# First attention layer by pairs of heads: one scaling and one addition a pair, three PSUM banks, 12 of 16 key tiles split

## The chip, the cores and the metric

One Trainium2 chip, 8 cores. Each core computes one batch element of 2048 nodes and 256 features, on its own; there is no traffic between cores. The metric is the device time of the slowest core, in microseconds.

## The reference

Two layers on x (8, 2048, 256) with one adjacency (2048, 2048). What matters is the first:

```python
q, k, v = (x @ W.T + b) in 4 heads of 64          # layer 0
scores = clip(q . k / sqrt(64), -10, 10)           # chunks of 256 keys
scores = where(mask == 0, -10, scores)
attn = softmax(scores, axis=-1)                    # over each chunk of 256 keys alone
ctx = sum over chunks of attn @ v
out = layernorm(ctx @ Wo.T + bo + x) * gamma + beta
x = layernorm(x + out)
# layer 1: h = x @ W, e = leaky_relu(s1[i] + s2[j]) masked by adj,
# out = softmax(e) @ h,  x = layernorm(x + out)
```

The softmax is taken within each chunk, so each product of a head and a chunk has its own sum to divide by, and the eight divided results are added.

## The kernel before

A core works through a setup (weights, Q, K, V in 16-bit halves, first part of the adjacency), then the first layer's attention in NB = 4 blocks of 512 queries, then the second layer in 32 steps. A block has STEPS = 32 steps, one for each head and chunk of 256 keys (KT = 2 key tiles of 128), head by head: `h, j = s // CH, s % CH` with CH = 8. A step runs through five engines, each with its order written out by hand in its own `attend`:

- TensorE, `score` (L1170): four matmuls 128x512 into S[s % 2], keys as weights, so that scores stand transposed.
- VectorE, `clip` (L789): clips and masks in one operation, S and `limit` (the adjacency as a bound) to probs[s % 4].
- ScalarE, `exps` (L576): exp in place, f32.
- The rests. probs is f32. A key tile in SPLIT_TILES (9 of 16) is used as its upper 16 bits (`pbf`, a view) and a 16-bit rest, f32 value minus upper part. `rest` on VectorE (L796) makes it for tile 0 of chunks 0, 3, 6, `rest` on GpSimd (L432) for tile 1 of chunks 0, 1, 3, 4, 6, 7.
- TensorE, `pv`, LAG = 3 steps behind the score: for four query groups of 128 and the two tiles, either three 16-bit matmuls (L1196 to L1198) or one f32 matmul (L1200, two records) into O[s % 2]. Column DH of each group is the sum.
- VectorE, `recip` (L808) and `scale` (L823): one over the sums, and the product times it into one of OSB = 3 slots of osb (into ctxs for the first chunk of a head).
- GpSimd, `accumulate` (L426): ctxs += osb, at step s for the step LAG + 1 before.

Between the steps stand, by step number, the rest of the work. For the block before: `mix_T` and `mix_project` (transposed context times Wo; TensorE, with copies on ScalarE, L583, and VectorE, L847), additions of bo, beta, gamma and x on GpSimd (L442, L447, L286, L292), both normalisations (L829, L836, L610, GpSimd's `rstd` L414, L416), and `x1T`, the transposed x1 for layer two (L1228, L588, L876). For the block after: `transpose_adj` (L1116) in ADJ_STEPS, 8 transposes of 16-bit tiles into one of two banks of C, read by ScalarE's `make_limit` (L553). In block 2 GpSimd's queue also issues the last adjacency loads (L403). ScalarE's `make_mask` (L602) prepares layer two. Bank pairs: S four, O two, C two, all eight banks of PSUM. In layer two GpSimd makes the same kind of rest over 1,024 elements (`g_rest`, L242).

## Time and profile before

| what | us |
|---|---|
| median of three runs (lowest, highest) | 567.23 (565.07, 613.31) |
| profiled execution, its time | 565.58 |
| its span on the slowest core | 563.8 |
| attention of layer one, four blocks | 79.4 to 386.5 |

The 40-slice view of the page: attention fills slices 6 to 27, the second layer's steps the last nine. "Busy" is the time in which an engine had an instruction in work; a matmul's end is modelled, so TensorE's pace is read from starts. An idle time is put down to what released the engine.

### The profile page before, as it was taken

The numbers are of one execution on the slowest core, as the hardware profiler recorded it, in microseconds if no ns is written. First come the engines' busy times: TensorE is split into PE (matmuls) and PEld (weight loads), VectorE is DVE, ScalarE is ACT, GpSimd is POOL, SyncE is SP. The second block draws the span as 40 slices with busy tenths as digits, with TensorE's granted clock in tenths as the row PEclk, the third lists the DMA queues.
The fourth block names the chain that finished last, engine by engine and source line by source line (L and its number), as shares of the span: only waits on it lengthen the run. The fifth ranks groups of instructions, "written<-read, shape, count | busy, mean of one in ns | idle before, by whom it ended". The sixth has DMA issues, their size and how long they took to land.

```text
span 563.8 us, 11938 instructions; the slowest of 8 cores (558.6 to 563.8 us)
## 1 busy us (share of the span) xinstructions
PE 486.8 (86%) x4808; PEld 371.5 (66%) x4808; DVE 451.5 (80%) x810; ACT 362.2 (64%) x449; POOL 328.3 (58%) x356
## 2 busy tenths in 40 slices
PE   3549979899999999899799999988445999999994
PEld 2325547688887887678577787767321677777783
DVE  1333889999999999999999999998879679884523
ACT  2316765487567987487676686663446686969760
POOL 3240127577688796887885788967201454656560
PEclk9778999999999999999999999999765799999998
DMA  7999930010000002500502000020000000000102
GB/s 150 132 177 193 165 80 2 4 36 2 2 1 3 1 3 76 76 2 3 75 2 76 1 3 1 1 76 2 39 0 0 2 1 1 20 19 2 38 1 74
DMA packets 19414, 21.73 MB, mean 39 GB/s; under 512 B 1440, under 2 KB 17824, under 8 KB 19360
## 3 DMA queue, kind: packets, MB, share of 16 engines
q0 software_dynamic: 7488, 8.39, 10.6%
q1 hardware_dynamic: 11872, 12.59, 8.2%
q8 instruction: 38, 0.62, 0.5%
q14 instruction: 16, 0.13, 0.1%
HBM read 23.07 MB, written 2.10 MB: 45 GB/s over the span
## 4 chain that ended last, share of the span: by engine, by line
PE 47%; DVE 27%; issue 8%; ACT 7%; DMA 6%; POOL 4%; POOLq 0%; ACTq 0%; DVEq 0%
DVE probs L789 10%; PE S L1170 8%; PE O L1200 7%; DMA limit<-adj 6%; PE S L1290 5%; PE S L1289 5%; PE S L1291 5%; PE S L1124 4%; DVE prest L796 4%; DVE osb L823 3%; PE O L1267 3%; PE O L1269 3%; ACT probs L576 3%; PE C L1124 2%; DVE Q L764 2%
## 5 line engine op out<-in xcount | busy, mean ns | idle before, releaser
L576 ACT ACTIVATE probs<-probs,lift 128x1024 f32<-128x1024 f32 x128 | 146.6, 1147 | 92.9 <-DVE probs L789 91.9
L789 DVE SCALAR_TENSOR_TENSOR probs<-S,limit 128x1024 f32<-128x1024 f32 x128 | 155.3, 1215 | 6.7 <-PE S L1170 6.2
L432 POOL TENSOR_TENSOR prest<-probs 128x512 f16<-128x512 f32 x96 | 104.7, 1091 | 60.8 <-ACT probs L576 60.5
L1170 PE MATMUL S<-Q,K 128*128 128x512 f16 x512 | 131.4, 379 | 5.0 <-DVE probs L789 2.3
L1200 PEld LDWEIGHTS O<-V,probs 128*128 128x128 f32 x896 | 123.0, 191 | 15.1 <-POOL prest L432 4.6
L1200 PE MATMUL O<-V,probs 128*128 128x65 f32 x896 | 126.3, 275 | 2.1 <-POOL prest L432 1.3
L426 POOL TENSOR_TENSOR ctxs<-ctxs,osb 128x256 f32<-128x256 f32 x112 | 90.5, 808 | 7.7 <-DVE osb L823 5.1
L1196 PE MATMUL O<-V,probs 128*128 128x65 f16 x576 | 76.9, 193 | 6.5 <-DVE osb L823 5.3
L1197 PE MATMUL O<-V,probs 128*128 128x64 f16 x576 | 77.4, 194 | 0.0
L1198 PE MATMUL O<-V,prest 128*128 128x65 f16 x576 | 76.5, 192 | 0.0
L1196 PEld LDWEIGHTS O<-V,probs 128*128 128x128 bf16 x576 | 64.8, 115 | 14.1 <-DVE prest L796 4.4
L1291 PE MATMUL S<-V,prest 128*128 128x257 f16 x256 | 70.2, 274 | 0.0
L1170 PEld LDWEIGHTS S<-Q,K 128*128 128x128 f16 x512 | 44.5, 99 | 38.4 <-DVE probs L789 3.5
L242 POOL TENSOR_TENSOR prest<-probs 128x1024 f16<-128x1024 f32 x16 | 30.3, 1893 | 54.2 <-ACT probs L678 54.2
L1197 PEld LDWEIGHTS O<-V,probs 128*128 128x128 bf16 x576 | 54.0, 97 | 4.6
L796 DVE TENSOR_TENSOR prest<-probs 128x512 f16<-128x512 f32 x48 | 55.1, 1148 | 1.8 <-ACT probs L576 1.8
L1198 PEld LDWEIGHTS O<-V,prest 128*128 128x128 f16 x576 | 54.3, 99 | 0.0
L823 DVE TENSOR_TENSOR osb<-O,rz 128x256 f32<-128x256 f32 x112 | 47.5, 425 | 3.9
L242 POOL TENSOR_TENSOR prest<-K 128x1024 f16<-128x1024 f32 x16 | 30.3, 1893 | 26.1 <-ACT K L678 26.1
L553 ACT ACTIVATE limit<-C,floor 128x1024 bf16<-128x1024 bf16 x32 | 34.7, 1098 | 11.6 <-PE C L1116 11.5
L1290 PE MATMUL S<-V,probs 128*128 128x256 f16 x128 | 36.0, 281 | 0.0
L602 ACT ACTIVATE limit<-limit,floor 128x1024 bf16<-128x1024 bf16 x32 | 35.9, 1135 | 0.0
(152 smaller groups left out, 918.2 us busy)
## 6 DMA issues: line engine op xcount, KB each, us to landing
limit<-adj POOLq DMA_DIRECT2D x12, 512.0 KB, 28.1
xin<-x SPq DMA_DIRECT2D x6, 512.0 KB, 5.1
K<-K SPq DMA_DIRECT2D x8, 256.0 KB, 5.0
Q<-x1t SPq DMA_DIRECT2D x4, 512.0 KB, 3.2
out<-x1t SPq DMA_DIRECT2D x3, 512.0 KB, 2.9
x1t<-x SPq DMA_DIRECT2D x2, 512.0 KB, 19.2
Q<-adj POOLq DMA_DIRECT2D x4, 256.0 KB, 6.2
WTh<-adj POOLq DMA_DIRECT2D x2, 256.0 KB, 4.0
```

Of the source, the lines that this page charges most:

```text
L426: pool.tensor_tensor(dst, dst, osb[:, t % OSB, :, :], ALU.add).then_inc(summed, 1)
L432: pool.tensor_tensor(prest[:, rest_slot(s, 1), :], probs[:, s % 4, 1, :], pbf[:, s % 4, 1, :], ALU.subtract).then_inc(pool_rest_made, 1)
L576: act.activation(probs[:, s % 4, :, :], probs[:, s % 4, :, :], ACT.Exp, scale=1.0 / SC, bias=lift[:, 0:1]).then_inc(exped, 1)
L789: dve.scalar_tensor_tensor(probs[:, s % 4, :, :], S[:, s % 2, :, :], -CLIP, limit[:, j * KT:(j + 1) * KT, blk(n)], ALU.max, ALU.min).then_ ...
L796: dve.tensor_tensor(prest[:, rest_slot(s, 0), :], probs[:, s % 4, 0, :], pbf[:, s % 4, 0, :], ALU.subtract).then_inc(rest_made, 1)
L823: dve.tensor_tensor(dst, o_step(t)[0], rz[:, t % 2, :].unsqueeze(2).to_broadcast([P, NT, DH]), ALU.mult).then_inc(o_scaled, 1)
L1170: last = pe.matmul(S[:, s % 2, i, :], lhsT=K[:, h, m * P:(m + 1) * P], rhs=Q[:, n, h, :], start=r == 0, stop=r == 1)
L1196: pe.matmul(o, lhsT=hi, rhs=Vp[:, m, 0, h, :], start=i == 0, stop=False)
L1197: pe.matmul(o[:, 0:DH], lhsT=hi, rhs=Vp[:, m, 1, h, 0:DH], start=False, stop=False)
L1198: last = pe.matmul(o, lhsT=rest, rhs=Vp[:, m, 0, h, :], start=False, stop=i == KT - 1)
L1200: last = pe.matmul(o, lhsT=probs[:, s % 4, i, cols], rhs=V[:, m, h * DV:(h + 1) * DV], start=i == 0, stop=i == KT - 1)
L1291: last = pe.matmul(acc[:, 0:F + 1], lhsT=lo, rhs=Vg[:, m, 0, 0:F + 1], start=False, stop=end)
```

## The change

Steps now go by pairs of heads. Sixteen steps cover two heads and eight chunks: two steps for each chunk, one a head; the order of the two heads alternates from pair to pair, `head(t)`. A pair p of steps has two products, in two neighbouring banks of a four-bank tensor R (O is its first two banks, C its last two): banks 0 and 1 for even p, 1 and 2 for odd p (its first step writes bank 2). `recip` and `scale` run once a pair, over 8 sums and 2x4x64 elements, at even steps; `accumulate` once a pair, 512 elements, at odd steps. OSB is 2. What had both banks of C in attention has bank D = C[:, 1] alone: transposes of the adjacency of blocks 1 to 3, `mix_T`, `mix_project` two groups at a time, and `x1T` in two halves (steps 28 and 31).

SPLIT_TILES has 12 tiles. GpSimd rests both tiles of chunks 0, 2, 4, 6 in one instruction and tile 1 of chunks 1, 3, 5; VectorE tile 1 of chunk 7. `mix_T(n, 0)` moves from step 2 of the next block to step 23 of its own. Adjacency steps move from 15 to 18 and 22 to 25 to 13 to 16 and 18 to 21, GpSimd's late loads from steps 16 to 19 to 14 to 17. The masks spread to other steps. Layer two is as before.

```diff
-    DVE_REST = (0, 3, 6)
-    POOL_REST = (0, 1, 3, 4, 6, 7)
-    SPLIT_TILES = sorted([KT * j for j in DVE_REST] + [KT * j + 1 for j in POOL_REST])
-    OSB = 3
+    DVE_REST = {7: (1, 2)}
+    POOL_REST = {0: (0, 2), 1: (1, 2), 2: (0, 2), 3: (1, 2), 4: (0, 2), 5: (1, 2), 6: (0, 2)}
+    SPLIT_TILES = sorted(KT * j + i for r in (DVE_REST, POOL_REST) for j in r for i in range(*r[j]))
+    OSB = 2
...
-        O = ctx.enter_context(nc.psum_tensor("O", [P, 2, BLK], F32))
-        C = ctx.enter_context(nc.psum_tensor("C", [P, 2, BLK], F32))
+        R = ctx.enter_context(nc.psum_tensor("R", [P, 4, BLK], F32))
+        O, C = R[:, 0:2, :], R[:, 2:4, :]
+        D = C[:, 1, :]
...
+        def lim_tile(n, u):
+            return Cb[:, u % 2 if n == 0 else 1, :]
+        def chunk(t):
+            return t % (2 * CH) // 2
+        def bank(t):
+            return ((0, 1), (2, 1))[t // 2 % 2][t % 2]
+        def head(t):
+            return t % STEPS // (2 * CH) * 2 + (t % 2 + t // 2) % 2
+        def pair_banks(p):
+            return R[:, p % 2:p % 2 + 2, :]
...
-        ADJ_STEPS = (15, 16, 17, 18, 22, 23, 24, 25)
-        MASK_STEPS = (5, 7, 8, 9, 10, 12, 13, 20)
+        ADJ_STEPS = (13, 14, 15, 16, 18, 19, 20, 21)
+        MASK_STEPS = (2, 4, 8, 10, 12, 22, 26, 30)
...
+            def accumulate(p):
+                g = p // CH % 2
+                dst = ctxs[:, :, g * P:(g + 1) * P]
+                if p % CH > 0:
+                    pool.wait_ge(o_scaled, p + 1)
+                    pool.wait_ge(summed, adds(p) + AHEAD)
+                    pool.tensor_tensor(dst, dst, osb[:, p % OSB, :, :], ALU.add).then_inc(summed, 1)
+            def rest(t):
+                if chunk(t) in POOL_REST:
+                    i = slice(*POOL_REST[chunk(t)])
+                    pool.wait_ge(exped, t + 1)
+                    pool.tensor_tensor(prest[:, t % 4, i, :], probs[:, t % 4, i, :], pbf[:, t % 4, i, :],
+                                       ALU.subtract).then_inc(pool_rest_made, 1)
...
+                    t = n * STEPS + s
+                    if t >= 1:
+                        rest(t - 1)
+                    if t >= LAG + 2 and t % 2 == 1:
+                        accumulate((t - LAG - 2) // 2)
...
+            def recip(p):
+                sums = pair_banks(p)[:, :, 0:NT * DV].rearrange("p b (t d) -> p b t d", t=NT)[:, :, :, DH]
+                dve.wait_ge(pv_done, 2 * p + 2 + AHEAD)
+                dve.reciprocal(rz[:, p % 2, :, :], sums).then_inc(rz_made, 1)
+            def scale(p):
+                n, g = p // (2 * CH), p // CH % 2
+                dve.wait_ge(rz_made, p + 1)
+                if p % CH > 0:
+                    dst = osb[:, p % OSB, :, :]
+                    dve.wait_ge(summed, adds(max(p - OSB + 1, 0)) + AHEAD)
+                else:
+                    dst = ctxs[:, :, g * P:(g + 1) * P]
+                    if n > 0:
+                        dve.wait_ge(cT_psum, n * 2 - 1 + g + AHEAD)
+                o = pair_banks(p)[:, :, 0:NT * DV].rearrange("p b (t d) -> p b t d", t=NT)[:, :, :, 0:DH]
+                dve.tensor_tensor(dst.rearrange("p t (b d) -> p b t d", b=2), o,
+                                  rz[:, p % 2, :, :].unsqueeze(3).to_broadcast([P, 2, NT, DH]),
+                                  ALU.mult).then_inc(o_scaled, 1)
...
+                    if t > LAG and t % 2 == 0:
+                        recip((t - LAG - 1) // 2)
+                        scale((t - LAG - 1) // 2)
...
-                if u >= 2:
-                    pe.wait_ge(lim_made, n * 2 * NT + u - 1)
+                if n > 0:
+                    pe.wait_ge(lim_made, n * 2 * NT + u)
+                elif u >= 2:
+                    pe.wait_ge(lim_made, u - 1)
...
-                if not head:
-                    pe.wait_ge(o_scaled, t - 1)
+                if t > 2:
+                    pe.wait_ge(o_scaled, t // 2 - 1 + t % 2)
...
+                        o = R[:, bank(t), q * DV:(q + 1) * DV]
...
-            def x1T(n):
+            def x1T(n, h):
...
-            pe_mix = {2: lambda n: mix_T(n, 0), 5: lambda n: mix_T(n, 1),
+            pe_mix = {5: lambda n: mix_T(n, 1),
                       8: lambda n: mix_project(n, 0), 9: lambda n: mix_project(n, 1),
-                      10: lambda n: mix_project(n, 2), 11: lambda n: mix_project(n, 3),
-                      29: x1T}
+                      11: lambda n: [mix_project(n, t) for t in (2, 3)],
+                      28: lambda n: x1T(n, 0), 31: lambda n: x1T(n, 1)}
```

## Rows read from the trace of the kernel before

**Rows 1.** Cores' view: median span and granted clock of each die.

```profile
die 0 (median of its cores): 560.1 us, clock 0.943
die 1 (median of its cores): 560.4 us, clock 0.940
```

**Rows 2.** By stretch: start:end, length; PE, PEld, DVE, ACT, POOL busy; PEclk, DMA share, GB/s.

```profile
79.40:155.30 75.90, 72.53 (x857) 56.77 (x858) 73.59 (x121) 47.25 (x43) 51.37 (x57) 1.00 0.06 15
155.30:228.10 72.80, 72.06 (x869) 58.50 (x867) 68.15 (x129) 56.15 (x58) 60.07 (x65) 1.00 0.05 16
228.10:308.60 80.50, 73.41 (x862) 58.76 (x860) 76.95 (x129) 57.59 (x59) 62.67 (x71) 1.00 0.23 41
308.60:386.50 77.90, 74.04 (x871) 58.78 (x869) 73.69 (x138) 50.33 (x52) 63.25 (x68) 1.00 0.05 15
```

**Rows 3.** Chain that ended last, 120 to 130 us (start, us, what).

```profile
124.53 0.86 PE S L1170 x4
125.39 1.73 PE O L1200 x16
```

**Rows 4.** TensorE's timeline: first and last of 24 starts of a split step.

```profile
200.53 0.19 PE L1196 MATMUL O<-V,probs 128*128 128x65 f16 x1
...
201.22 0.19 PE L1198 MATMUL O<-V,prest 128*128 128x65 f16 x1
```

**Rows 5.** Costliest groups by line (busy, mean ns | idle before).

```profile
L789 DVE SCALAR_TENSOR_TENSOR probs<-S,limit 128x1024 f32<-128x1024 f32 x128 | 155.3, 1215 | 6.7 <-PE S L1170 6.2
L576 ACT ACTIVATE probs<-probs,lift 128x1024 f32<-128x1024 f32 x128 | 146.6, 1147 | 92.9 <-DVE probs L789 91.9
...
L432 POOL TENSOR_TENSOR prest<-probs 128x512 f16<-128x512 f32 x96 | 104.7, 1091 | 60.8 <-ACT probs L576 60.5
L426 POOL TENSOR_TENSOR ctxs<-ctxs,osb 128x256 f32<-128x256 f32 x112 | 90.5, 808 | 7.7 <-DVE osb L823 5.1
...
L796 DVE TENSOR_TENSOR prest<-probs 128x512 f16<-128x512 f32 x48 | 55.1, 1148 | 1.8 <-ACT probs L576 1.8
...
L823 DVE TENSOR_TENSOR osb<-O,rz 128x256 f32<-128x256 f32 x112 | 47.5, 425 | 3.9
...
L553 ACT ACTIVATE limit<-C,floor 128x1024 bf16<-128x1024 bf16 x32 | 34.7, 1098 | 11.6 <-PE C L1116 11.5
...
L242 POOL TENSOR_TENSOR prest<-probs 128x1024 f16<-128x1024 f32 x16 | 30.3, 1893 | 54.2 <-ACT probs L678 54.2
...
L808 DVE RECIPROCAL rz<-O 128x4 f32<-128x4 f32 x128 | 22.1, 173 | 1.9 <-PE O L1198 1.2 <-PE O L1200 0.7
```

**Rows 6.** Who waited for whom, 76 to 380 us (us in total, times, longest).

```profile
ACT probs L576 <- DVE probs L789: 91.9, 91, 4.4
POOL prest L432 <- ACT probs L576: 57.7, 41, 9.5
```

**Rows 7.** Timelines of GpSimd and VectorE: rests and additions, undisturbed and met.

```profile
81.87 2.69 POOL L432 TENSOR_TENSOR prest<-probs 128x512 f16<-128x512 f32 x2 [9.46 <-ACT probs L576]
...
244.37 0.69 DVE L796 TENSOR_TENSOR prest<-probs 128x512 f16<-128x512 f32 x1
...
248.60 1.04 POOL L432 TENSOR_TENSOR prest<-probs 128x512 f16<-128x512 f32 x1 [0.27 <-ACT probs L576]
249.60 1.18 POOL L426 TENSOR_TENSOR ctxs<-ctxs,osb 128x256 f32<-128x256 f32 x1
...
251.74 0.72 POOL L426 TENSOR_TENSOR ctxs<-ctxs,osb 128x256 f32<-128x256 f32 x1
...
282.49 1.27 POOL L292 TENSOR_TENSOR r<-r,xin 128x512 f32<-128x512 f32 x1
```

**Rows 8.** DMA issues: late adjacency loads, last column us to landing; a VectorE rest beside one.

```profile
Q<-adj POOLq DMA_DIRECT2D x4, 256.0 KB, 6.2
...
276.44 4.73 DVE L796 TENSOR_TENSOR prest<-probs 128x512 f16<-128x512 f32 x1 [0.89 <-ACT probs L576]
```

**Rows 9.** By stretch, columns as in rows 2: what follows attention.

```profile
380.00:432.00 52.00, 28.90 (x220) 21.59 (x218) 43.65 (x95) 23.38 (x57) 13.81 (x18) 0.75 0.03 13
```

More of the change, by code:

```diff
@@ L516, in _ @@
                 attend(n, False)
[L517 to L520 removed]
+            rest(TB - 1)
+            for p in range(TB // 2 - 2, TB // 2):
+                accumulate(p)
             for s in sorted(pool_mix):
@@ L628, in attend @@
                         make_limit(n + 1, ADJ_STEPS.index(s))
-                    if s == 30 and not first:
-                        x1T_value(n - 1)
+                    if s in (29, 31) and not first:
+                        x1T_value(n - 1, (s - 29) // 2)
             def leaky(k):
@@ L709, in _ @@
             normalise(1, NB - 1, 0, x1t)
-            x1T_value(NB - 1)
+            for h in range(2):
+                x1T_value(NB - 1, h)
             read_h(NB - 1)
@@ L1075, in _ @@
                 run_max(0, m)
-            x1T_rest(NB - 1)
+            for h in range(2):
+                x1T_rest(NB - 1, h)
             for m in range(7, early):
@@ L1241, in attend @@
                         pe.wait_ge(k_split, NB + AHEAD)
-                    score(n, s, head=first and s < 2)
+                    score(n, s, no_wait=first and s < 2)
                     if first and s == LAG:
@@ L1246, in attend @@
                     if s >= LAG:
-                        pv(n, s - LAG, head=first and s < LAG + 2)
+                        pv(n, s - LAG)
                     elif not first:
```

202 lines of the change are left out of this document (89 added, 113 removed).

## The prediction

> **What bounds the kernel now.** I read the clocks of the cores first: the two dies stand level [rows 1], so one core can stand for all. The changed code is the first layer's attention, four blocks of 32 steps, so next come the busy times by block [rows 2]. Summed over the four blocks they cover 307.1 us of the 563.8 us span: TensorE busy 292.0, VectorE 292.4, ScalarE 211.3, GpSimd 237.4. Two engines are both at 95% and take turns. TensorE's share is a modelled one, so I price it by start times. A step is one head by 256 keys. Its four score matmuls take 0.86 us (x4 in the chain, [rows 3]). A key tile that is not split (f32) costs 1.73 us for 16 instructions, which are 8 tile-and-query groups, so 0.216 us a group [rows 3]. A split tile has three 16-bit matmuls in a group; 24 of them start from 200.53 to 201.22, one every 0.030 us, 0.09 us a group [rows 4]. With 9 of 16 tiles split, one head's eight steps are 8 x 0.86 + 9 x 4 x 0.09 + 7 x 4 x 0.216 = 16.2 us, 2.02 a step, 64.7 a block. Adjacency transposes and output projection bring block 1 to about 72, and it took 72.8. VectorE's row sum is 8 x (1.215 + 0.173 + 0.425) + 3 x 1.148 = 17.9 us for eight steps [rows 5], much the same. The waits agree: ScalarE waits 91.9 us for the clip and GpSimd 57.7 us for the exponentials, so both have room [rows 6]; VectorE's clips and TensorE's matmuls wait little (the clip 6.7 us in all, [rows 5]).
>
> **The change part by part.** TensorE: 12 of 16 tiles split instead of 9. Three tiles times four groups move from 0.216 to 0.09 us: 1.5 us a head and block, 24 us over sixteen. The new attention floor is 8 x 0.86 + 12 x 4 x 0.09 + 4 x 4 x 0.216 = 14.7 us for eight steps. Blocks fall from 72.5, 72.1, 73.4 and 74.0 to about 66 to 68, 268 in all.
>
> VectorE: 48 rests become 16, at 1.148 us each minus 36.7 us. 128 reciprocals and 128 scalings become 64 of each with twice the width. No wide pair is shown. For the scaling the bounds are 0.425 (as now) and 0.85 (two old ones); I take 0.69, an undisturbed rest of 512 elements on VectorE [rows 7]. For the reciprocal I take 0.18, between 0.173 and 0.35. This gives minus 22.1 + 11.5 and minus 54.4 + 44.2, about 20 us less. VectorE comes to 292 - 57 = 235 us. It drops out as the bound, and splitting the transposed x1 copies into halves costs it only a few tenths.
>
> GpSimd: this is the price. Its rests were 96 of 512 elements, 104.7 us [rows 5]. Now chunks 0, 2, 4 and 6 rest both tiles in one instruction and 1, 3 and 5 one tile: 64 of 1,024 elements and 48 of 512. The wide one is shown by the second layer, 1.893 us [rows 5]; the narrow one is 1.04 when nobody disturbs it [rows 7]. 121.2 + 49.9 = 171.1 us, 66.4 more. The additions go from 112 of 256 elements (90.5 us) to 56 of 512. Not shown: bounds 1.04 (a rest of 512) and 1.62 (two old additions); I take 1.27, the residual addition, the same shape and type [rows 7]. 71.1 us, 19.4 less. An addition or rest that meets a VectorE rest takes 0.45 longer (1.18 against 0.72, [rows 7]); 16 meetings at most, 7.2 us, while those of today are in the old means. GpSimd's sum is 237.4 + 66.4 - 19.4 + 7.2 = 291.6 us, against 268 on TensorE and 235 on VectorE. So GpSimd takes the bound over, only 15 us under the present 307.1.
>
> The same 512-element rest takes 1.04 us on GpSimd and 0.69 on VectorE [rows 7], 1.5 times. The Trainium skill, GPSIMD Engine Reference, section 4.1 (Engine selection), speaks against the change: it gives elementwise work of two inputs to VectorE and calls GpSimd about twice as slow. GpSimd's tile-rests go from 96 to 176; by that factor (an estimate) the 80 new ones would cost 80 x 0.69 x 2 = 110 us and not 66, and the stage would grow by some 40 us. The trace's own durations stand, so the sum above is kept.
>
> Idle time of GpSimd has to be added. Its first rest starts at 81.9 [rows 7], 2.5 us after the stage began; its last rest is two steps before the end, so about 4 us follow it. Chunk 7 gives it no rest, and there it can lack exponentials: the path from a score to the next rest is 0.86 + 1.2 + 1.15 us and TensorE must first finish the products before; walked from the last rest of chunk 6, GpSimd has its queued rest and two additions for 4.3 us and the next exponential is ready after 4.2. I take 0.5 us for each of 8 rounds, 4 us (bounds 0 and the rival below).
>
> New waits. (a) Adjacency transposes of blocks 1 to 3 have one PSUM bank instead of two, so each waits until ScalarE has read the one before. Behind it on TensorE are the next scores. The loop is score 0.86, clip 1.22, exp 1.15, limit 1.10 [rows 5], transposes about 0.5: 4.9 us for two steps, 2.45 a step on 8 steps of three blocks. Against 2.1 that is 8.4 us if nothing hides it; GpSimd is behind in steps 18 to 21 anyway, where its y additions stand, so I take 1 us. (b) The pair's second step waits for the scaling of the pair before. TensorE has 2.4 us between, VectorE needs 0.18 + 0.69 and perhaps a rest: nothing, up to 0.5 us where a rest falls in. (c) Two osb slots instead of three: the scaling waits for the addition two pairs back, with VectorE's next clip behind it; GpSimd may lag three steps, and TensorE's own wait for the rest holds it at two. Nothing. (d) The output projection uses one bank too, with a wait for the mix read in step 11, at most 0.5 us a block, hidden under GpSimd. (e) The transposed x1 in halves in steps 28 and 31: TensorE waited for the normalising in step 29 before, now in 28 and 31; the same, in GpSimd's cover. (f) The four late adjacency loads go from steps 16 to 19 on GpSimd's queue to 14 to 17, and their transposes from 22 to 25 to 18 to 21: four steps (8.8 us) for a landing of 6.2 us [rows 8], hidden with 2 us to spare. A VectorE rest that meets these issues is held for up to 4.73 us [rows 8] (the longest of three), and block 2 takes 80.5 us where block 1 takes 72.8 [rows 2]. It can happen again, as chunk 7's rests stand at the same steps, but VectorE now has about 15 us of room in a block, so I charge 0; uncovered, up to 8 us. (g) mix_T(3,0) leaves the tail: 0.6 us less.
>
> Sum: 291.6 + 2.5 + 4 + 4 + 1 = 303.1 us against 307.1, minus 4.0, and minus 0.6 in the tail. The profiled execution took 565.6 us (span 563.8 and 1.8 around it), so 561.0; it lies 1.6 under the median of 567.2, so I predict 563 us as a median, 0.8% faster. A difference of about 2% can be told from none.
>
> **The rivals.** First, GpSimd is never short of work: 291.6 + 6.5 = 298.1, about 9.6 less in all, 557.6 us. With additions of 1.04 us instead of 1.27 a further 12.9 goes, down to 545, still above TensorE's floor. For it: 57.7 us of GpSimd's waiting is there to fill. Against it: additions as cheap as a rest are not shown, and both engines that bound now reach 95%, not 98.
>
> Second, slower. The work is uneven by pair of steps and only three steps of look-ahead even it out. A pair with both tiles split costs GpSimd 2 x 1.89 + 1.27 = 5.05 us and TensorE 3.16; one with one tile 3.35 against 4.16; chunk 7 1.27 against 4.16. Averages 30.25 against 29.3 per sixteen steps. If each pair cost the larger of the two it would be 4 x 5.05 + 4 x 4.16 = 36.8, 6.6 more, 53 us over eight rounds. Half of that, 26 us, gives 324.5, plus 17.4, so 584 us. It decides when the unevenness costs about 20 us in place of the 4 in my sum, so when less than two thirds of it is evened out. For it: GpSimd's mix work comes in bursts (four operations of 1.27 in steps 17 to 21). Against it: the hand walk above, and two equal engines today lose only 15 us.
>
> Third, the clock. It is 1.00 in all four blocks, where TensorE is busy 91 to 99% [rows 2]; behind them, with TensorE 56% busy, it is 0.75 [rows 9]. At 268 of 303 us busy (88%) it should hold. If a tenth of the stage fell to 1.2 GHz, TensorE's 27 us would be 54 and about 25 of it would show: 588 us. The Trainium skill, TensorE: Matmul & The Clock Gate, part 1 (What's actually happening), has throttled as the default and activity as what lifts it, which speaks the same way and bears only on this rival.
>
> Fourth, the change does not do what it says: the adj loop and the stalls of (f) both show, 8.4 + 8, which eats the gain and gives about 575 us.
>
> **How the numbers follow.** Forecast 0.50, GpSimd always fed 0.15, uneven work 0.20, clock 0.04, loop and stalls 0.11. Faster by over 2% means under 555.9: most of the cheap-addition part of the first rival and the forecast's lower edge, 0.13. Slower by over 2% (over 578.6): the second and third rival for the most part, 0.19. Within 2%: 0.68. The range 552 to 580 leaves out about 0.08 below and 0.12 above.
>
> **What would show it.** Right: GpSimd busy 285 to 295 us in the stage with idle under 15; VectorE at 230 to 240; ScalarE's wait for the clip still large, VectorE now waiting for scores, and TensorE waiting for GpSimd's rests; additions at 1.27, wide rests at 1.89, wide scalings at 0.69. Wrong: GpSimd idle over 30 us in the stage (second rival), transposes waiting for the limit over 5 us (fourth), a clock under 1.00 in a block (third), or wide additions near 1.04.

## The result, and the profile after

The changed kernel took 584.41 us (median of four runs, 583.97 to 586.95); the kernel before, run beside it, 566.63. The ratio is 1.033 [1.030, 1.036]: slower by 3.3%, where 563 us was forecast. 584 lies outside the range of 552 to 580. The profiled execution took 586.95 us (span 585.2). In some executions, whatever the kernel, the cores of one die show a lower granted clock and take some per cent longer; the ratios and all times from here on leave these out, which makes the kernel before 566.03.

The first view to read again is the cores' one. The dies stand level, as in [rows 1], but the granted clock is a little lower.

```profile
die 0 (median of its cores): 579.2 us, clock 0.927
die 1 (median of its cores): 577.5 us, clock 0.932
```

Then the stretches of the four blocks, for [rows 2] (columns as there; the stretches here begin at the blocks' own starts).

```profile
79.20:154.00 74.80, 65.83 (x851) 48.77 (x852) 61.28 (x76) 45.76 (x42) 59.80 (x46) 0.95 0.06 16
154.00:235.10 81.10, 71.34 (x935) 54.56 (x932) 63.08 (x93) 56.98 (x59) 73.61 (x57) 0.98 0.05 15
235.10:321.00 85.90, 74.25 (x941) 56.72 (x938) 65.19 (x93) 57.96 (x61) 75.08 (x61) 0.94 0.20 38
321.00:408.90 87.90, 75.63 (x937) 57.57 (x934) 65.56 (x99) 51.40 (x54) 73.62 (x55) 0.92 0.04 14
sum 329.70, PE 287.05 PEld 217.62 DVE 255.10 ACT 212.09 POOL 282.12; mean PE 71.76 PEld 54.41 DVE 63.78 ACT 53.02 POOL 70.53
```

The reader should see two things. GpSimd is now busy for 282.1 us, below the 291.6 that the sum gave it, so its load was not underestimated. But the stage lasts 329.7 us: GpSimd stands idle for 329.7 - 282.1 = 47.6 us, where my sum allowed about 11.5. And no engine fills its place; the stage has no engine at 95% any more. Block 0 kept its length, and blocks 1 to 3, which have the mix, the normalising and the adjacency between their steps, grew.

By unit the sizes are these (groups by line with shapes apart, over the whole span: busy us, mean ns | idle before), for [rows 5].

```profile
L461 POOL TENSOR_TENSOR prest<-probs 128x1024 f16<-128x1024 f32 x64 | 121.0, 1895 | 28.6 <-ACT probs L601 28.4
...
L454 POOL TENSOR_TENSOR ctxs<-ctxs,osb 128x512 f32<-128x512 f32 x56 | 72.8, 1300 | 13.5 <-DVE osb L846 13.4
...
L461 POOL TENSOR_TENSOR prest<-probs 128x512 f16<-128x512 f32 x48 | 50.1, 1044 | 4.4 <-ACT probs L601 4.3
...
L846 DVE TENSOR_TENSOR osb<-R,rz 128x512 f32<-128x512 f32 x56 | 38.7, 692 | 1.9
...
L831 DVE RECIPROCAL rz<-R 128x8 f32<-128x8 f32 x64 | 12.9, 201 | 10.1 <-PE R L1231 9.1
...
L824 DVE TENSOR_TENSOR prest<-probs 128x512 f16<-128x512 f32 x16 | 12.5, 779 | 0.6 <-ACT probs L601 0.6
...
L866 DVE SCALAR_TENSOR_TENSOR nmr<-mv,rs 128x4 f32<-128x4 f32 x12 | 11.6, 966 | 7.0 <-POOL rs L445 7.0
...
L761 DVE TENSOR_TENSOR xin<-x1t,cTl 128x256 f32<-128x256 f32 x4 | 5.1, 1335 | 0.0
```

Wide rest 1.895 (forecast 1.89), narrow rest 1.04 (1.04), addition 1.30 (1.27), wide scaling 0.692 (0.69), wide reciprocal 0.20 (0.18). The last two rows are new to the argument. L866 makes the shift of a normalisation, four elements a partition; the kernel before took 0.39 us for one on average, this one 0.97 (on core 3 within attention 0.62 and 1.78). L761 makes products for the second layer's weights in block 0: 1.34 us each, 0.55 before.

Who waited for whom, 76 to 400 us (us in all, times, longest), for [rows 6]:

```profile
ACT probs L601 <- DVE probs L816: 111.0, 94, 6.0
DVE probs L816 <- PE S L1201: 57.3, 49, 3.7
POOL prest L461 <- ACT probs L601: 32.7, 20, 7.6
...
PE R L1229 <- POOL prest L461: 11.7, 9, 2.3
PE R L1147 <- ACT limit L578: 11.2, 12, 3.5
...
PE R L1269 <- ACT x1t L635: 7.2, 3, 2.4
```

VectorE's clip now waits 57.3 us for scores (6.2 before), so VectorE is out of the way, as forecast. TensorE waits, above all in three places: for GpSimd's rests (11.7), for ScalarE's limit behind the adjacency transposes (L1147, 11.2), and for the normalised x1 ahead of its transposes (L1269, 7.2 in three waits, one a block). These are waits in which nobody makes up lost time.

The third of them is worth reading from the timeline, for the same eight microseconds occur in blocks 1, 2 and 3. Start, us, engine, line, and in brackets the idle time before it:

```profile
382.39 1.28 POOL L454 TENSOR_TENSOR ctxs<-ctxs,osb 128x512 f32<-128x512 f32 x1
...
383.95 1.04 POOL L445 TENSOR_TENSOR rs<-rs,mhalf 128x4 f32<-128x4 f32 x1
...
384.96 2.89 POOL L461 TENSOR_TENSOR prest<-probs 128x1024 f16<-128x1024 f32 x2
385.02 1.85 DVE L866 SCALAR_TENSOR_TENSOR nmr<-mv,rs 128x4 f32<-128x4 f32 x1 [1.45 <-POOL rs L445]
386.80 2.34 DVE L816 SCALAR_TENSOR_TENSOR probs<-S,limit 128x1024 f32<-128x1024 f32 x2
...
386.91 0.21 PE L1229 MATMUL R<-V,probs 128*128 128x65 f16 x1 [1.86 <-POOL prest L461]
...
388.04 1.15 ACT L601 ACTIVATE probs<-probs,lift 128x1024 f32<-128x1024 f32 x1 [3.23 <-DVE probs L816]
...
389.10 1.07 ACT L635 ACTIVATE x1t<-r,nmr,rs 128x256 f32<-128x256 f32 x2
...
390.22 1.12 PE L1269 MATMUL R<-ident,x1t 128*128 128x128 f32 x4 [2.41 <-ACT x1t L635]
...
391.13 1.91 PE L1201 MATMUL S<-Q,K 128*128 128x512 f16 x4
...
393.08 1.23 DVE L816 SCALAR_TENSOR_TENSOR probs<-S,limit 128x1024 f32<-128x1024 f32 x1 [3.11 <-PE S L1201]
```

VectorE first waits 1.45 us for GpSimd's power (L445), which stood behind a wide rest and an addition. Then its shift of four elements, at 0.16 us in other places, starts 0.06 us after a rest of 1,024 elements (the first, 1.89 us long, of the two in that line) and ends when that rest ends, after 1.85 us. ScalarE waits 3.23 us for the clip behind it, and the x1 normalising stands behind that exponential. TensorE starves first for the rest and then for x1. The next score then takes 1.91 us for its four matmuls where 1.02 is usual. That is the granted clock, seen in 3-us windows (columns as in rows 2):

```profile
385.00:388.00 3.00, 0.96 (x25) 0.79 (x24) 2.98 (x3) 0.00 (x0) 3.00 (x3) 1.00 0.00 0
388.00:391.00 3.00, 0.78 (x4) 0.78 (x5) 1.94 (x4) 2.96 (x4) 2.12 (x2) 0.64 0.00 0
391.00:394.00 3.00, 3.00 (x17) 2.03 (x15) 0.92 (x1) 1.19 (x3) 2.71 (x2) 0.50 0.28 101
394.00:397.00 3.00, 3.00 (x19) 2.08 (x17) 0.31 (x1) 1.63 (x2) 1.84 (x2) 0.50 0.83 254
397.00:400.00 3.00, 3.00 (x25) 2.63 (x24) 1.75 (x3) 1.53 (x2) 0.46 (x1) 0.66 0.00 0
```

TensorE had been busy for 0.96 and 0.78 us of two stretches of 3, and the clock fell from 2.4 to 1.2 GHz (1.00 to 0.50) for most of the next 9 us. In block 0 the same happens behind L761 (timeline):

```profile
99.17 1.27 POOL L454 TENSOR_TENSOR ctxs<-ctxs,osb 128x512 f32<-128x512 f32 x1
...
100.38 5.11 DVE L761 TENSOR_TENSOR xin<-x1t,cTl 128x256 f32<-128x256 f32 x4
...
100.41 3.07 POOL L461 TENSOR_TENSOR prest<-probs 128x1024 f16<-128x1024 f32 x2
103.44 1.44 POOL L454 TENSOR_TENSOR ctxs<-ctxs,osb 128x512 f32<-128x512 f32 x1
...
106.66 2.28 ACT L601 ACTIVATE probs<-probs,lift 128x1024 f32<-128x1024 f32 x2 [6.00 <-DVE probs L816]
...
106.77 1.86 PE L1201 MATMUL S<-Q,K 128*128 128x512 f16 x4 [3.49 <-DVE probs L816]
```

Four products of 0.55 us take 5.11 us beside a wide rest, a narrow one (the two in one line) and the addition behind them, and the next scores run at 1.2 GHz (1.86 us).

The Trainium skill, GPSIMD Engine Reference, section 8 (Key points), says that GpSimd shares its SBUF interfaces with VectorE and contends with VectorE's instructions that have two SBUF inputs. The trace agrees: L866, L761 and the rest L824 have two SBUF inputs and are held, that is, last longer than they do alone. The clip (L816) and the scaling (L846) read one of theirs from PSUM, and kept 1.218 and 0.692 us beside all these wide rests.

### The profile page after: what moved, and what is told of

It is laid out like the page before. It is cut to its first block, busy times and chain, and to the rows that moved or that the text cites. A ratio compares the mean times of both kernels' runs of the same rounds, so it can differ in the third digit from the quotient of the medians.

```text
span 585.2 us, 12072 instructions; the slowest of 8 cores (575.1 to 585.2 us)
## 1 busy us (share of the span) xinstructions
PE 481.2 (82%) x5000; PEld 355.9 (61%) x5000; DVE 413.8 (71%) x654; ACT 362.7 (62%) x453; POOL 376.6 (64%) x325
## 4 chain that ended last, share of the span: by engine, by line
PE 39%; POOL 24%; DVE 16%; issue 8%; DMA 6%; ACT 6%; POOLq 0%; ACTq 0%; DVEq 0%
POOL prest L461 12%; DMA limit<-adj 6%; POOL ctxs L454 6%; PE S L1201 5%; PE S L1334 5%; PE S L1333 5%; PE S L1335 5%; PE R L1233 4%; DVE probs L816 4%; PE S L1155 4%; PE R L1311 3%; PE R L1313 3%; ACT probs L601 2%; DVE nmr L866 2%; DVE Q L791 2%
## 5 line engine op out<-in xcount | busy, mean ns | idle before, releaser
L816 DVE SCALAR_TENSOR_TENSOR probs<-S,limit 128x1024 f32<-128x1024 f32 x128 | 154.9, 1218 | 57.6 <-PE S L1201 57.3
L461 POOL TENSOR_TENSOR prest<-probs 128x1024 f16<-128x1024 f32 (+1 forms) x112 | 170.1, 1530 | 33.0 <-ACT probs L601 32.7
L1229 PE MATMUL R<-V,probs 128*128 128x65 f16 x768 | 104.0, 195 | 15.1 <-POOL prest L461 11.7
L1229 PEld LDWEIGHTS R<-V,probs 128*128 128x128 bf16 x768 | 88.4, 118 | 30.8 <-POOL prest L461 15.5
L1230 PE MATMUL R<-V,probs 128*128 128x64 f16 x768 | 104.2, 196 | 0.0
L1231 PE MATMUL R<-V,prest 128*128 128x65 f16 x768 | 103.1, 193 | 0.0
L1233 PE MATMUL R<-V,probs 128*128 128x65 f32 x512 | 93.5, 291 | 4.5 <-POOL prest L461 2.9
L1233 PEld LDWEIGHTS R<-V,probs 128*128 128x128 f32 x512 | 86.8, 202 | 16.7 <-POOL prest L461 5.4
L454 POOL TENSOR_TENSOR ctxs<-ctxs,osb 128x512 f32<-128x512 f32 x56 | 72.8, 1300 | 13.5 <-DVE osb L846 13.4
L1230 PEld LDWEIGHTS R<-V,probs 128*128 128x128 bf16 x768 | 73.0, 99 | 4.6
L1231 PEld LDWEIGHTS R<-V,prest 128*128 128x128 f16 x768 | 73.2, 100 | 0.0
L939 DVE SCALAR_TENSOR_TENSOR R<-limit,s,R 128x512 f32<-128x512 bf16 x56 | 42.2, 753 | 2.0
L846 DVE TENSOR_TENSOR osb<-R,rz 128x512 f32<-128x512 f32 x56 | 38.7, 692 | 1.9
```

What stands on the lines that cost most here:

```text
L454: pool.tensor_tensor(dst, dst, osb[:, p % OSB, :, :], ALU.add).then_inc(summed, 1)
L461: pool.tensor_tensor(prest[:, t % 4, i, :], probs[:, t % 4, i, :], pbf[:, t % 4, i, :], ALU.subtract).then_inc(pool_rest_made, 1)
L816: dve.scalar_tensor_tensor(probs[:, s % 4, :, :], S[:, s % 2, :, :], -CLIP, limit[:, j * KT:(j + 1) * KT, blk(n)], ALU.max, ALU.min).then_ ...
L1229: pe.matmul(o, lhsT=hi, rhs=Vp[:, m, 0, h, :], start=i == 0, stop=False)
L1230: pe.matmul(o[:, 0:DH], lhsT=hi, rhs=Vp[:, m, 1, h, 0:DH], start=False, stop=False)
L1231: last = pe.matmul(o, lhsT=rest, rhs=Vp[:, m, 0, h, :], start=False, stop=i == KT - 1)
```

## The experiments

The stage before attention ends between 70 and 79 us, core by core and whatever the kernel, so beside the whole time I read the **attention length** from each profile: from the first clip's start to the last scaling's start, median of the eight cores. What follows attention is 177 us in either kernel, so the whole loss lies in attention, 19.5 us (the whole times differ by 18.4, as the start of attention moves). Each ratio is against the kernel before as it ran beside that experiment; its medians lay between 564.4 and 566.0 us.

| kernel | attention us | time us | ratio to before |
|---|---|---|---|
| before | 308.1 | 566.0 | 1 |
| after | 327.6 | 584.4 | 1.033 [1.030, 1.036] |
| e1 shift on GpSimd | 315.0 | 573.3 | 1.014 [1.012, 1.017] |
| e2 filled wait | 320.7 | 578.6 | 1.024 [1.021, 1.026] |
| e3 pairs, nine tiles | 325.4 | 580.3, 581.1 | |
| e4 heads, twelve tiles | 331.9 | 588.9 | 1.041 [1.038, 1.045] |
| e5 e1 and W1 later | 311.4 | 569.3, 571.9 | |
| e6 e1 without the loop | 312.2 | 570.0 | 1.008 [1.007, 1.010] |
| e7 wide rests halved | 329.6 | 587.0 | 1.038 [1.034, 1.043] |
| e8 narrow rests, twelve tiles | 329.1 | 585.6 | 1.036 [1.034, 1.037] |
| e9 e5 with ten tiles | 304.6 | 561.8, 561.9 | |
| e10 e5, VectorE takes a share | 317.9 | 578.2 | 1.023 [1.013, 1.033] |
| e11 e5 without the loop | 307.3 | 565.6 | 1.001 [0.998, 1.005] |
| e12 before, shift on GpSimd | 300.8 | 557.7 | 0.986 [0.980, 0.992] |
| e13 nine tiles, VectorE rests | 321.8 | 581.0, 583.0 | |
| e14 nine tiles, GpSimd rests | 313.6 | 571.3 | 1.012 [1.010, 1.015] |
| e15 e9 without the loop | 297.3 | 554.0, 554.4 | 0.982 [0.979, 0.985] |
| e16 before, one bank | 311.1 | 570.5 | 1.012 [1.006, 1.017] |
| e17 e9, loop spaced | 309.8 | 568.5 | 1.007 [1.004, 1.009] |

The times are medians; where two stand, they are the only two.

### e1: the shift of the normalising made by GpSimd

```diff
+                if kind < 2:
+                    pool.wait_ge(ln_rstd[kind], g + 1)
+                    pool.tensor_scalar(nmrp[:, :], mv[:, :, 0], -1.0, None, ALU.mult).then_inc(ln_neg, 1)
+                    pool.wait_ge(ln_neg, 2 * g + kind + 1)
+                    pool.tensor_tensor(nmr[:, :], nmrp[:, :], rs[:, 1, :], ALU.mult).then_inc(ln_shift[kind], 1)
...
-                       16: lambda g: shifts(0, g),
-                       26: lambda g: shifts(1, g)}
...
-                if s in (16, 26):
...
+                if s in (14, 24):
```

Behind attention, the last block's normalising moves with it, from steps 16 and 26 to 14 and 24.

> The mean's shift (nmr) of both normalisations in layer one is made by GpSimd right behind its rstd, and VectorE's two shift operations a block are gone. Theory A (a chain: VectorE is held in step 26 for 3.2 us, 1.45 waiting for rstd and 1.85 behind a wide GpSimd rest; the clip, the exponential and the normalising come late, TensorE waits 2.4 us for x1T in step 28 and then runs 9 us at 1.2 GHz): the wait of 2.4 us shrinks below 1, the clock stays at 1.00 behind steps 28 of blocks 1 to 3, time falls by 8 to 15 us, to 570 to 576. Theory B (GpSimd's load, unevenly spread, is what counts, and it gets about 0.7 us more here): time within 3 us of the changed kernel's 584.

573.3 us, 11.1 less than after, and attention 12.6 less. On GpSimd the two operations take 0.24 and 0.20 us. The wait for x1t is gone from the list. The clock is hardly better (mean over 80 to 380 us 0.96 to 0.98 by core, after 0.95 to 0.97). The clock behind step 28, which theory A had at 1.00, still falls there, though for a shorter time (core 3: 3 to 4 us in each of the three blocks, in after 3 to 10), and it falls in other places too. So the chain of VectorE's held shift is real and was the largest single piece, but not all.

### e2: TensorE kept at work in that wait

```diff
+    FILL = 10
...
+            def fill(n):
+                pe.wait_ge(cT_split, (n + 1) * 2 + 1)
+                for i in range(FILL):
+                    pe.matmul(D, lhsT=K1[:, 0, 0:P], rhs=K1[:, 0, 0:BLK], start=True, stop=True)
...
+                if h == 0 and n < NB - 1:
+                    fill(n)
```

> Ten matmuls of 512 columns into bank D, which nobody reads, stand ahead of TensorE's wait for x1T in step 28 (2.2 us of work in a wait of 2.4). Nothing else moves. Theory C (the lowered clock behind that wait costs by itself): clock 1.00 in the 9 us behind it in blocks 1 to 3, time 8 to 12 us lower, 572 to 576. Theory B (TensorE at half clock is hidden behind GpSimd): the clock stays up but time changes by under 3 us. If the clock falls all the same, the wait for the rest in step 27 was enough to lower it.

5.8 us less, and attention 6.9 less. In block 2 the fall was avoided:

```profile
307.43 0.65 PE L1278 MATMUL R<-ident,x1t 128*128 128x128 f32 x4 [0.26 <-ACT x1t L636]
307.92 1.03 PE L1202 MATMUL S<-Q,K 128*128 128x512 f16 x4
```

The mean clock over 80 to 380 us rose only to 0.96 to 0.98, as it still falls elsewhere. The gain lies between the 8 to 12 us of theory C and the under 3 of theory B. The wait itself is filled and not shortened: in both kernels the first x1 transposes start 5.20 to 5.21 us after VectorE's shift, on every core and in each of the three blocks (390.22 against 385.02 above). What changed is the way from there to the second half of them, 6.63 us on every core where after needs 8.0 to 10.9. So most of the 6.9 us is what the lowered clock behind this one wait costs, as far as a run with ten more matmuls in the queue can show it.

### e3 and e4: one half of the change each

e3 has the pairs and the banks, with the nine split tiles of before; e4 is the kernel before with twelve split tiles and nothing else.

```diff
e3, against after
-    DVE_REST = {7: (1, 2)}
+    DVE_REST = {0: (0, 1), 3: (0, 1), 6: (0, 1)}
-    POOL_REST = {0: (0, 2), 1: (1, 2), 2: (0, 2), 3: (1, 2), 4: (0, 2), 5: (1, 2), 6: (0, 2)}
+    POOL_REST = {j: (1, 2) for j in (0, 1, 3, 4, 6, 7)}
e4, against before
-    DVE_REST = (0, 3, 6)
-    POOL_REST = (0, 1, 3, 4, 6, 7)
+    DVE_REST = (0, 2, 4, 6)
+    POOL_REST = (0, 1, 2, 3, 4, 5, 6, 7)
```

> The changed kernel (pairs, three banks) with the nine split tiles and the distribution of before: VectorE rests tile 0 of chunks 0, 3, 6, GpSimd tile 1 of chunks 0, 1, 3, 4, 6, 7, no wide rest. GpSimd falls by 70 us to about 212, TensorE rises by 24 us. Theory B: the load and the width of the rests are the loss, so this runs at 560 to 568, TensorE-bound. Rival D (the pair structure itself, one bank for the rest of the work and fewer steps of slack, is the loss): 575 to 585.

> The kernel before, head by head, with the same twelve split tiles: VectorE rests tile 0 of chunks 0, 2, 4, 6, GpSimd tile 1 of all eight, none wide. TensorE's floor falls by 24 us, GpSimd has 33 us more (270), VectorE 18 us more (310 in attention). Theory: VectorE is the bound here and the time is 578 to 590, so that more split tiles without pairs bring nothing either; if instead TensorE had been the only bound of before, 550 to 560.

e3 was the surprise: 580.3 us with GpSimd lightly loaded. From its list of waits:

```profile
POOL prest L461 <- ACT probs L601: 100.3, 59, 9.5
...
PE R L1147 <- ACT limit L578: 9.2, 11, 2.2
...
PE R L1269 <- ACT x1t L635: 5.1, 3, 1.8
```

GpSimd waits 100 us for exponentials, so its load can't be what makes this kernel slow; the theory that all the loss comes from GpSimd's work fell here. The waits of TensorE for the limit and x1t are nearly those of after. e4 came as expected, 588.9. Over before, attention grew by 17.3 us in e3, by 23.8 in e4, and by 19.5 in the kernel that has both: the halves don't add up, so each holds a loss of its own that the other hides or replaces.

### e5 and e6: the other two waits, one at a time, on e1

e5 moves the products for the second layer's weights (L761) from the steps of wide rests to steps 15 to 18. e6 takes away TensorE's wait for the limit; ScalarE makes the limit of blocks 1 to 3 from K1 instead of from the transposed adjacency, and so no longer waits for those transposes either; what e6 gains is an upper bound for TensorE's side alone.

```diff
e5
-            dve_w1 = {10: w1_products, 13: w1_columns, 17: w1_rest}
+            dve_w1 = {15: w1_products, 16: w1_columns, 18: w1_rest}
e6
-                if n > 0:
-                    pe.wait_ge(lim_made, n * 2 * NT + u)
-                elif u >= 2:
+                if n == 0 and u >= 2:
```

> The first experiment's kernel, and the two W1 operations of block 0 moved from VectorE's steps 10 and 13 to 15 and 16, where chunk 7 leaves GpSimd without rests (the third from 17 to 18, ScalarE's from 15 to 17). Theory A (VectorE's operations with two SBUF inputs are held until the running GpSimd instruction ends, and a hold long enough halves TensorE's clock behind it): the four products take about 2 us instead of 5.1, TensorE's wait of 3.5 us and the 7 us at half clock behind it go, time falls by 4 to 8 us from 573.9 to 566 to 570. If holds don't matter beyond step 26: under 2 us.

> The first experiment's kernel with the dependency of the one-bank loop taken out for blocks 1 to 3: TensorE makes the same transposes but doesn't wait for ScalarE, and ScalarE's limit reads as many elements from a constant SBUF tile (so adjacency of those blocks is left out and all their keys count as masked). Work and instructions stay. Theory: the single bank costs what TensorE waits there, 8.5 us in e1, and its effect on the clock: 8 to 12 us less, 562 to 566. Theory B (GpSimd is behind anyway, so this wait is covered): under 3 us.

Attention is 3.6 and 2.8 us shorter than in e1; both are real (every core of either run is shorter than every core of e1) and small. e5's gain is a little under the least that was expected of it, and e6 is a miss for the theory behind it: 3.3 us of time where 8 to 12 were told, next to theory B's under 3.

### e7 and e8: the width of the rests

```diff
e7: each wide rest as two of 512
-                    pool.tensor_tensor(prest[:, t % 4, i, :], probs[:, t % 4, i, :], pbf[:, t % 4, i, :],
-                                       ALU.subtract).then_inc(pool_rest_made, 1)
+                    for i in range(*POOL_REST[chunk(t)]):
+                        last = pool.tensor_tensor(prest[:, t % 4, i, :], ...)
+                    last.then_inc(pool_rest_made, 1)
e8: twelve tiles, no wide rest
+    DVE_REST = {j: (0, 1) for j in (0, 2, 4, 6)}
+    POOL_REST = {j: (1, 2) for j in range(8)}
```

> The changed kernel with each rest of 1,024 elements on GpSimd as two of 512 (1.00 + 1.04 us from start to end instead of 1.89): 64 instructions and about 10 us more work for GpSimd, but a VectorE operation that has to wait for a GpSimd instruction waits 1.04 us at most instead of 1.89. Theory A (the length of a hold counts): 575 to 583. Theory B (GpSimd's load counts): 588 to 594.

> The changed kernel, the same twelve tiles, all rests narrow: VectorE tile 0 of chunks 0, 2, 4, 6, GpSimd tile 1 of all eight. GpSimd 38 us less (about 244), VectorE 48 rests more (about 300 with what they wait for each other). Compared with the same distribution head by head (589.5): theory A and the sum of loads: pairs save VectorE 20 us, so 572 to 582. If the pair structure loses by itself (one bank, pair-wise scaling): 588 to 598.

Both came out between or beside the numbers of the theories. e7, 587.0 us, is 2.6 us slower than after, with runs that overlap (584.65 to 589.84 against 583.97 to 586.95): 64 more starts on GpSimd are paid, and if shorter holds give VectorE anything, it is no more than these take. Its clock is lower too (0.91 to 0.93 by core over the whole run, after 0.92 to 0.94). Its time decides nothing, but its trace shows what sets a hold. The shift ahead of the x1 transposes, 1.85 us long in blocks 1 to 3 of after, takes 0.99 to 1.00 us in all three blocks and on all eight cores, the length of the rest of 512 that now runs beside it (core 3, block 2):

```profile
303.07 2.03 POOL L461 TENSOR_TENSOR prest<-probs 128x512 f16<-128x512 f32 x2
303.12 1.00 DVE L867 SCALAR_TENSOR_TENSOR nmr<-mv,rs 128x4 f32<-128x4 f32 x1 [1.09 <-POOL rs L445]
```

In e8 GpSimd has an even load of one narrow rest a step and VectorE has 64 rests instead of 16; 585.6, no better than after. An even load alone brings nothing if VectorE pays for it.

### e9 and e10: two ways to unload GpSimd

From e5, GpSimd rests only tile 1 of chunks 2 and 6. In e9 tile 0 of these is then not split (ten tiles in all); in e10 VectorE rests it (still twelve).

```diff
e9
-    POOL_REST = {0: (0, 2), 1: (1, 2), 2: (0, 2), 3: (1, 2), 4: (0, 2), 5: (1, 2), 6: (0, 2)}
+    POOL_REST = {0: (0, 2), 1: (1, 2), 2: (1, 2), 3: (1, 2), 4: (0, 2), 5: (1, 2), 6: (1, 2)}
e10, the same and
-    DVE_REST = {7: (1, 2)}
+    DVE_REST = {2: (0, 1), 6: (0, 1), 7: (1, 2)}
```

> Experiment 5's kernel (shift on GpSimd, W1 operations moved) with ten split tiles instead of twelve: GpSimd rests only tile 1 of chunks 2 and 6, so 32 wide rests become narrow. GpSimd 27 us less (about 265), TensorE 16 us more (about 276 at full clock). Theory B (what is left above the kernel before is GpSimd's load): 556 to 563, GpSimd waits of TensorE (11.6 us in e5) under 4. Theory: TensorE's own work counts as much now: 568 or more.

> Experiment 5's kernel, still twelve tiles, but tile 0 of chunks 2 and 6 is rested by VectorE and not by GpSimd: GpSimd 27 us less, VectorE 32 rests more (22 us undisturbed, up to 40 with holds), TensorE as in e5. Theory B: 558 to 566, as VectorE has room (251 of 321 us busy). Theory A (VectorE's operations with two SBUF inputs are what holds up the chain): 570 to 578.

Both take 32 x (1.895 - 1.045) = 27 us from GpSimd. e9 gains 6.8 us of attention, although its two tiles fewer give TensorE 2 x 4 x 16 x (0.216 - 0.09) = 16 us more ([rows 3, 4]); with 561.8 and 561.9 us (no interval) it is the first version on this frame below before. TensorE's waits for GpSimd's rests fell from 11.6 to 7.9 us, not under 4 as expected. e10 loses 6.5; theory B had it at 558 to 566, as VectorE seemed to have room. The groups of rests in e10 show what VectorE pays:

```profile
L468 POOL TENSOR_TENSOR prest<-probs 128x512 f16<-128x512 f32 x80 | 88.8, 1118 | 14.0 <-ACT probs L608 13.7
...
L831 DVE TENSOR_TENSOR prest<-probs 128x512 f16<-128x512 f32 x48 | 48.4, 1008 | 0.6 <-ACT probs L608 0.6
```

A VectorE rest costs 1.01 us on average and not the 0.69 of an undisturbed one, and GpSimd's narrow rest rises from 1.047 in e9 to 1.118.

### e11, e15, e16, e17: the adjacency loop

e11 is e5 with e6's edit; e15 is e9 with it. e16 gives the kernel before one bank for the transposes of blocks 1 to 3. e17 is e9 with the eight adjacency steps spread.

```diff
e16, against before
-            Cb[:, u % 2, :]
+            Cb[:, u % 2 if n == 0 else 1, :]
-                if u >= 2:
-                    pe.wait_ge(lim_made, n * 2 * NT + u - 1)
+                if n > 0:
+                    pe.wait_ge(lim_made, n * 2 * NT + u)
+                elif u >= 2:
+                    pe.wait_ge(lim_made, u - 1)
e17, against e9
-        ADJ_STEPS = (13, 14, 15, 16, 18, 19, 20, 21)
+        ADJ_STEPS = (12, 13, 15, 16, 18, 19, 21, 22)
```

> Shift on GpSimd, W1 moved, and the one-bank dependency taken out as in experiment 6 (adjacency of blocks 1 to 3 left out). If the three causes add up (10.5, 3.3 and 3.6 us of the 18): 565 to 568. If they cover each other: 569 to 571.

> Experiment 9 (ten tiles) with the one-bank dependency out as in experiment 6 (adjacency of blocks 1 to 3 left out). TensorE waits 6.8 us for the limit in e9. If the single bank costs what TensorE waits: attention 6 us shorter, 298 to 300, 555 to 558. If it is covered: within 2 us of experiment 9.

> The kernel before with one thing of the change: the adjacency transposes of blocks 1 to 3 use one bank and each waits for the limit before it, steps as they were. The loop of 4.9 us for two steps against the 4.2 to 4.3 that these steps take now, 8 steps in three blocks: attention 4 to 9 us longer, 570 to 575. If covered by VectorE's load: under 2 us.

> Experiment 9 (pairs, ten tiles, shift on GpSimd, W1 moved) with the adjacency steps in four pairs with gaps, 12, 13, 15, 16, 18, 19, 21, 22, in place of two runs of four. If the loop from transpose to transpose is the cost: TensorE's wait for the limit falls from 6.8 to under 4 us and attention from 304.6 to 299 to 302, 557 to 560. If the dependency as such costs: within 1.5 us of experiment 9.

e11 is the sum of the three repairs: attention 327.6 - 12.6 (e1) - 3.6 (e5) - 2.8 (e6) = 308.6 expected, 307.3 measured, so they add. In e15 the loop is worth 7.3 us; that it hides less where GpSimd has less to do is my reading, and not tested further. In e16 the bank alone costs the kernel before 3.0 us of attention, less than the 4 to 9 expected, though the cores spread more (309.5 to 317.2 us, before 306.8 to 309.9) and the time of the slowest one grows by 6. The wait appears in its list where there was none of note:

```profile
PE C L1118 <- ACT limit L553: 6.1, 8, 1.7
```

e17 was a miss. The wait for the limit fell from 6.8 (e9) to 4.5 us (not under 4), but attention is 5.2 longer; with a transposition at step 12 a new wait came, for VectorE's read of the mix that uses the same bank:

```profile
PE R L1153 <- DVE r L884: 4.1, 2, 2.0
```

Spreading the steps in this way doesn't pay for the single bank, since transposes and mix share it.

### e12: e1's edit alone, on the kernel before

> The kernel before with nothing but the shift on GpSimd. There VectorE's shift of step 26 takes 0.8 us and holds nobody long. Theory A (the hold is made by the wide rests and the late rstd of the change): within 2 us of 566. If the move is a gain of its own, which has nothing to do with the change: 556 to 561.

The theory had it within 2 us of before, and it was faster: 557.7 us, 0.986 [0.980, 0.992]. Attention is 7.3 us shorter. The VectorE rests of block 2 between 262 and 283 us show where half of it is. First before (its slowest core; it is 4.72 us in core 0 too), then e12 (its slowest core; 2.57 and 0.69 in core 3):

```profile
268.40 2.12 DVE L796 TENSOR_TENSOR prest<-probs 128x512 f16<-128x512 f32 x1
...
276.44 4.73 DVE L796 TENSOR_TENSOR prest<-probs 128x512 f16<-128x512 f32 x1 [0.89 <-ACT probs L576]
276.74 0.59 POOL L403 DMA_DIRECT2D Q<-adj  x1
```

```profile
265.58 2.58 DVE L803 TENSOR_TENSOR prest<-probs 128x512 f16<-128x512 f32 x1
...
274.02 0.59 POOL L405 DMA_DIRECT2D Q<-adj  x1
274.08 0.69 DVE L803 TENSOR_TENSOR prest<-probs 128x512 f16<-128x512 f32 x1 [0.88 <-ACT probs L583]
```

The second of them is no longer held, though it still runs beside the last adjacency issue. Before, it started 0.30 us ahead of that issue, under a GpSimd addition, and ended only at 281.17, after the issue, two rests and another addition had followed on GpSimd; in e12 it starts 0.06 us behind the issue, just as the addition ahead of it ends. A few tenths of a microsecond decide which of the two happens. The rests of this stretch together are worth 4.73 + 2.12 - 2.58 - 0.69 = 3.6 us. The remaining 3.7 us can be the shift itself.

The cores add something to this. Before has four cores with 306.8 us of attention and a granted clock of 0.99 to 1.00 (80 to 380 us) and four with 309.3 to 309.9 and 0.98; e12 has six with 300.8 and 1.00 and two with 305.4 and 0.98. Between cores at the full clock the gain is 6.0 us, of which 2.4 are left for the shift. That bounds how much of e1's 12.6 us belongs to the change: 5 to 7 us (12.6 less 7.3 or 6.0) if the whole gain of e12 would have come in after as well, and 9 to 10 (12.6 less 3.7 or 2.4) if only the shift's part would.

### e13 and e14: nine tiles, with the rests on one engine or the other

Both are e5 with nine split tiles. e13 has the rests of before (VectorE 48, GpSimd 96 narrow ones), e14 gives VectorE 16 and GpSimd 48 wide and 32 narrow ones.

```diff
e13
+    DVE_REST = {j: (0, 1) for j in (0, 3, 6)}
+    POOL_REST = {j: (1, 2) for j in (0, 1, 3, 4, 6, 7)}
e14
+    DVE_REST = {7: (1, 2)}
+    POOL_REST = {0: (0, 2), 1: (1, 2), 3: (0, 2), 4: (1, 2), 6: (0, 2)}
```

> Experiment 3 (pairs, nine tiles, the rests of before: 48 on VectorE, 96 narrow ones on GpSimd) with the shift on GpSimd and W1 moved. Theory A (VectorE's rests are held behind GpSimd): between 568 and 576, over 5 us above experiment 14, attention 312 to 320. If the pair structure itself is slow, both are alike and above 570.

> The same nine tiles, the same total of rests, but GpSimd rests both tiles of chunks 0, 3 and 6 in wide instructions and tile 1 of 1 and 4, and VectorE only tile 1 of chunk 7 (16 rests). GpSimd about 252 us, VectorE 32 rests less. Theory A: 560 to 566, attention 304 to 309, with TensorE (floor 284) the bound. Theory B (GpSimd's load): slower than experiment 13.

Both are slower than expected, by 5 us or more, but e13 is the slower one, as told: attention 321.8 and 313.6. The same nine tiles cost 8.2 us less when GpSimd makes 32 more of the rests, though it works longer. In the group of VectorE's rests the mean is 999 ns in e13 and 777 in e14. So VectorE's rests are a good part of e3's 17.3 us too. e14 against e9 fits TensorE's work: one tile fewer is 8 us more for it, and attention is 9.0 longer.

## Why the prediction was wrong

**The cost of the parts** held for the units: every unit came within 3% of the forecast but the reciprocal (0.20 for 0.18). GpSimd's sum was 282.1 for 291.6: no meetings with VectorE rests (7.2 us charged, next to none found in means of 1.895 and 1.044 us), and the four additions of the mix at 1.27 to 1.28 us instead of the 1.27 to 1.54 of before. VectorE was put at 235 and came to 255. Its groups fell by 51 us and not 57 (shifts and products cost about 10 more by being held), and instructions that follow each other less closely overlap less in the busy time.

**Which engine bounds** was half right. GpSimd took over as the costliest engine behind TensorE in the chain (24% of the span), VectorE waits for scores and TensorE for rests, as "what would show it" said.

**The step that failed is the idle time added to GpSimd's sum.** I added 2.5 + 4 us at the ends, 4 in chunk 7 and 1 for the adjacency loop, 11.5 in all, and let everything else hide beside GpSimd. Measured were 47.6 us. Unlike a sum of busy times, a stage with three engines at 77 to 87% is set by chains through all of them. The terms that I priced at nothing or too low:

- (e) "the same, in GpSimd's cover": the x1 transposes cost TensorE 7.2 us of waits in three places and then half a clock. The chain runs through GpSimd (power behind a wide rest), VectorE (held shift, then the clip), ScalarE and TensorE. Its removal gave 12.6 us of attention, of which 5 to 10 belong to the change; the half clock alone is most of e2's 6.9. I had looked at TensorE's wait alone and not at what makes the shift late.
- Not in the prediction at all: instructions of VectorE with two SBUF inputs, held for the whole length of a rest that is now 1.9 us long. Rows 7 and 8 showed it for rests; I charged what such a meeting costs GpSimd (7.2 us) and put VectorE's side of it at 0. The products of block 0 cost 3.6 us (e5).
- (a) the loop with one bank: I worked out 8.4 us unhidden and took 1. It costs 2.8 to 4.1 us with GpSimd near the bound (e6, e11) and 3.0 on the kernel before (e16); with GpSimd unloaded it is 7.3 (e15), near that 8.4.
- Twelve tiles on GpSimd: going back to ten wins 6.8 us (e9) against 16 more on TensorE, so GpSimd's load counts for more than its 86% of busy time says. My reading is that it is idle at some moments and short at others; no run isolates that.

**The rivals.** The second one, uneven pairs, gave 584, the number that was measured, but not by its mechanism, so the match is luck. Its sum of 36.8 also counts eight additions a round where the averages beside it, and the code, have seven; with seven it comes to about 579. Evening out the pairs (e8) brought nothing, though there VectorE pays for it; e9, which evens and unloads at once, brought 6.8 of the 26 us that the rival charged, and the repaired holds, which it didn't have, brought 16 (12.6 in e1 and 3.6 in e5). Its sign that GpSimd would idle over 30 us was met, but held chains give the same sign, so it told nothing apart. The fourth was there with 11.2 us of waiting for the limit. The third was there in part: the clock was 0.92 to 0.98 in the blocks and not 1.00. I had tied it to TensorE's share of the whole stage, while it fell behind single waits of 2.4 to 3.5 us; by e2 the falls behind the x1 transposes cost up to 6.9 us. The Trainium skill, TensorE: Matmul & The Clock Gate, part 1 (What's actually happening), calls the slow level the default and activity what lifts it; here it shows as 1.91 us for a score of 1.02.
The first rival had no support: additions took 1.30 us.

**What stays open.** After all three repairs the changed kernel has the attention length of before (e11, 307.3 against 308.1), but the kernel before with the shift moved has 300.8. The 6.5 us between are not accounted for one by one; the load of twelve tiles is the likeliest, as ten tiles without the loop stand at 297.3 (e15), but this is argued and not shown. At nine tiles and with the shift moved, the new frame has 313.6 (e14) and the old one 300.8 (e12): the loop is 3 to 7 of these 12.8 us, and the rest was not found. How much of the loss is the clock by itself is known for the x1 transposes only (e2), not for its falls elsewhere. Splitting the x1 copies and the two osb slots were not tried alone.

**The better version.** e12 beats both kernels with 557.7 us; it is the kernel before with its eight shifts of the first layer moved. On the changed frame e9 reaches 561.8 and 561.9. e15's 554 us leaves out the adjacency of blocks 1 to 3 and so only tells what a second bank would be worth there.

## What to carry to other kernels

When a change frees the bound engine and loads another, the sum of the new one is only a floor: follow each cross-engine chain (statistics to power to shift to normalise to transpose) instruction by instruction, and ask at each what stands in front of it in its queue and what runs beside it. Widening an instruction on GpSimd lengthened the hold on the VectorE instruction with two SBUF inputs beside it, however small (1.85 us against 1.00 in e7); moving such small work to GpSimd itself gained in both kernels (e1, e12). Taking a PSUM bank away from a producer cost part of its round trip, and more of it showed where other work bounded the stage less (7.3 us in e15 against 2.8 to 4.1 in e6 and e11).
